# The first pair's x on ScalarE's DMA queue, and the second stack filled earlier

**Profiler page.** One profiled execution on the slowest core, in us unless ns is written; L12 is line 12 of the kernel. 1 busy time (PEld: TensorE's weight loads), 2 busy tenths in 40 slices (PEclk: granted clock), 3 DMA queues, 4 the chain that ended last, 5 costly groups with the idle time before them and its releaser, 6 DMA issues.

```text
span 220.7 us, 4082 instructions; the slowest of 8 cores (219.8 to 220.8 us)
## 1 busy us (share of the span) xinstructions
PE 211.6 (96%) x1322; PEld 189.8 (86%) x1322; DVE 158.1 (72%) x252; ACT 113.7 (52%) x214; POOL 108.0 (49%) x100
## 2 busy tenths in 40 slices
PE   7799899999999999999999999999999999999992
PEld 7699686998888999999899889999899889989982
DVE  1457799998999368955699439954799549852871
ACT  3456559673456445353474545552475545651432
POOL 3745874338907708471946455670946356400000
PEclk9999999999999999999999999999999999999999
DMA  7999952884102890288107841099108660461114
GB/s 141 258 277 303 289 152 34 216 254 120 62 9 51 218 284 14 46 235 271 74 0 214 199 160 48 11 265 284 62 1 204 164 255 3 94 205 37 48 48 143
DMA packets 14579, 31.74 MB, mean 144 GB/s; under 512 B 2144, under 2 KB 2400, under 8 KB 14560
## 3 DMA queue, kind: packets, MB, share of 16 engines
q1 hardware_dynamic: 11088, 20.98, 31.7%
q0 software_dynamic: 3328, 10.50, 18.7%
q10 hardware_dynamic: 144, 0.02, 0.1%
HBM read 23.09 MB, written 8.39 MB: 143 GB/s over the span
## 4 chain that ended last, share of the span: by engine, by line
PE 73%; DVE 4%; issue 2%; ACT 1%; ACTq 0%; DVEq 0%
PE acc_a L1125 21%; PE acc_c L1144 16%; PE acc_b L1144 15%; PE z_ps L1321 8%; PE z_ps L1349 3%; PE acc_c L1125 3%; PE acc_b L1125 3%; PE acc_a L1305 2%; PE acc_a L1144 1%; DVE m_lo L840 1%; PE acc_c L1112 1%; PE acc_a L1112 1%; DVE chain L861 1%; DVE m_raw L833 1%; DVE u_rest L874 1%
## 5 line engine op out<-in xcount | busy, mean ns | idle before, releaser
L896 DVE SCALAR_TENSOR_TENSOR b_now<-b_raw,b_now 64x1024 fp32r<-64x1024 f32 x16 | 23.5, 1468 | 9.7 <-ACT b_now L635 9.3
L1125 PE MATMUL acc_a<-m_lo,left_hi 128*128 128x512 f32 x76 | 29.7, 391 | 0.0
L635 ACT ACTIVATE b_now<-b_raw 128x1024 fp32r<-128x1024 f32 x16 | 18.4, 1155 | 19.3 <-PE z_ps L1349 18.3
L1125 PE MATMUL acc_a<-m_hi,left_hi 128*128 128x512 f32 x72 | 28.3, 393 | 0.0
L1125 PE MATMUL acc_a<-m_hi,left_lo 128*128 128x512 f32 x72 | 28.2, 391 | 0.0
L812 DVE TENSOR_TENSOR left_lo<-x_in,left_hi 128x512 fp32r<-128x512 f32 x32 | 24.0, 763 | 2.5 <-ACT left_hi L556 1.8
L434 POOL DMA_INDIRECT a_raw<-a_rows,rows x16 | 18.9, 1181 | 12.5 <-DVE m_quad L880 6.2
L1144 PE MATMUL acc_c<-m_quad,left_hi 128*128 128x288 f32 (+1 forms) x120 | 24.8, 288 | 0.1
L1144 PE MATMUL acc_c<-m_quad,left_lo 128*128 128x272 f32 (+1 forms) x120 | 24.5, 286 | 0.0
L1144 PE MATMUL acc_c<-m_lo,left_hi 128*128 128x256 f32 x120 | 24.1, 282 | 0.0
L434 POOL DMA_INDIRECT b_raw<-b_rows,rows x16 | 20.0, 1248 | 7.9 <-DVE b_now L896 4.8
(11 more groups left out here) (173 smaller groups left out, 504.2 us busy)
## 6 DMA issues: line engine op xcount, KB each, us to landing
x_in<-x SPq DMA_DIRECT2D x32, 256.0 KB
out<-z_out SPq DMA_DIRECT2D x27, 256.0 KB, 2.4
m_raw<-wt SPq DMA_DIRECT2D x8, 256.0 KB, 5.9
m_raw<-wt SPq DMA_DIRECT2D x4, 512.0 KB, 11.1
out<-s_sum SPq DMA_DIRECT2D x4, 256.0 KB
a_raw<-a_rows,rows POOLq DMA_INDIRECT x16
g_raw<-w,rows POOLq DMA_INDIRECT x16
b_raw<-b_rows,rows POOLq DMA_INDIRECT x16
```

What stands on the lines that cost most here:

```text
L635: nc.scalar.activation(b_now[:, s, :], b_raw[:, s, 0:O], ACT.Copy, scale=b_raw[:, s, O:O + 1]).then_inc(b_hi_ready[s], 1)
L896: nc.vector.scalar_tensor_tensor(low, b_raw[P // 2:P, s, 0:O], b_raw[P // 2:P, s, O:O + 1], low, ALU.mult, ALU.subtract)\
L1125: done = mm(to, part[:, n % LEFT_RING, k, :], side[:, k, :], start=starts and k == 0 and part is left_hi and side is hi, stop=k == KH - 1 ...
```

**Old kernel.**

- time, median of 3: 223.43 us (223.34 to 223.67)
- profiled execution: 223.08 us, span 220.7 us
- spans of the 8 cores: 219.8 to 220.8 us
- TensorE busy: 211.6 us (96%)
- VectorE / ScalarE / GpSimd busy: 158.1 / 113.7 / 108.0 us
- `ids` landed, VectorE's first instruction starts: 3.97 us
- ScalarE's function table load: 1.17 to 2.45 us
- each DMA issue of SyncE at the start: about 0.43 us

**Task.**

```python
# x: (128, 128, 1024); w: (8, 128, 128); W: (1024, 1024); A: (8, 16, 1024); Bm: (8, 1024, 16)
x = x + einsum('bct,bcd->bdt', x, w[subjects])
H = einsum('btd,od->bto', x, W)
xa = einsum('btd,brd->btr', x, A[adapters])
delta = einsum('btr,bor->bto', xa, Bm[adapters]) * scalings[adapters][:, None, None]
x = x + (H + delta)
```

**Patch.** The four x blocks of the first pair are issued by ScalarE, A11 ahead of the `ids` transfer and the other three behind it. SyncE issues only B11 before its wait for `a_started`, then B21, B12, B22 and the x of the second pair. In ScalarE's first pair `fill_stack(1, 0)` comes ahead of `split_left(5)`, and in VectorE's ahead of `split_left(4)` and `split_quads(0, 1)`.

```diff
+        def fetch_x(eng, name, g):
+            eng.dma_start(x_block(name), x[g, BLOCKS_X.index(name)].rearrange("p k c -> p (k c)")).then_inc(x_landed[name], 16)
...
@@ block.sync
-            load_x("A11", 0)
-            load_m("B11", 0)
-            load_m("B11", 1)
-            load_x("A21", 0)
-            load_m("B11", 2)
-            load_m("B11", 3)
-            load_x("A12", 0)
+            for h in range(4):
+                load_m("B11", h)
 
             sp.wait_ge(a_started, 2)
             for h in range(4):
                 load_m("B21", h)
-            load_x("A22", 0)
             for name in ("B12", "B22"):
@@ block.scalar
+            fetch_x(act, "A11", 0)
             act.dma_start(ids[:, :], tokens).then_inc(ids_landed, 16)
+            for name in ("A21", "A12", "A22"):
+                fetch_x(act, name, 0)
...
                 split_left(4)
                 split_quads(0, 1)
+                fill_stack(1, 0)
                 split_left(5)
-                fill_stack(1, 0)
                 split_u("C12", 0)
```

More of the change, by code:

```diff
@@ L349, in wait_u_free, with fetch_m @@
                 wait_over(eng, ("B11", "B12")[i - U_RING - 1])
+        def fetch_x(eng, name, g):
+            eng.dma_start(x_block(name), x[g, BLOCKS_X.index(name)].rearrange("p k c -> p (k c)")).then_inc(x_landed[name], 16)
+        def fetch_m(eng, name, h):
+            i, j = int(name[1]) - 1, int(name[2]) - 1
+            a, b = PIECES[name][h]
+            eng.dma_start(m_piece(name, h), wt[i, j, a // HK, :, a % HK * HALF:(a % HK + b - a) * HALF].rearrange("p (k c) -> p k c", k=b - a))\
+               .then_inc(m_landed[name][h], 16)
         block = ctx.enter_context(nc.Block())
@@ L362, in load_x @@
                         sp.wait_ge(sum_ready[{"A11": "S3", "A12": "S4", "A21": "S3", "A22": "S1"}[name]], turn(g - 1))
-                sp.dma_start(x_block(name), x[g, BLOCKS_X.index(name)].rearrange("p k c -> p (k c)")).then_inc(x_landed[name], 16)
+                fetch_x(sp, name, g)
             def load_m(name, h):
[L366 to L369, removed]
+                fetch_m(sp, name, h)
             def store_z(name, g):
```

**After the run.** The edit cost 1.1% of the run time.

The changed kernel takes 226.77 us (median of 9 runs, 225.66 to 229.75). The ratio to the kernel before, on the same chip, is 1.0111 with a 95% interval of 1.007 to 1.0153: it is slower by about 2.5 us (0.0111 x 224).

What follows compares the result with a forecast made beforehand. Weight arrival, above all B12's second half, was taken to bound TensorE, with VectorE tight until about 50 us. Transfers 0.5 us, stack 0.1 us, first wait nothing: 223.43 - 0.6 gives about 222.9 us, range 222.2 to 223.8 us.

Steps and rivals of the forecast that it cites:

- the delay of the ids: On ScalarE's queue the ids come behind A11, so A's gathers and SyncE's wait end some 0.5 to 1 us later.
- Issued bytes as a cushion: The 2 MB issued before SyncE's wait would cover most of its later end at 300 GB/s; perhaps a short gap opens.
- strongest way to the slower side: Gap at 5.25 us stays, later ids open up to 0.7 us ahead of B21: 224.0 us; slower by over 0.2%: 0.16.
- the idle stretch at 5.25 us: Transfer engines at 1 tenth and 36 GB/s from 5.25 to 6.0 us; with the slice before, about 1.1 us lost.
- the arrival of B12 governs: TensorE's 0.63 us wait for B12's second half governs; an earlier B11 alone would only lengthen the wait at 25.52 us.
- The wait that was left out: At the start, ScalarE's first copy moves back about 0.4 us, hidden by warm-up matmuls; VectorE's wait for ids was not counted.
- The expected gain from a second queue: Issuing x and B11 together on two queues fills about half of the 1.1 us lost around 5.25 us: 0.5 us gained.
- The term of 0.5 us: The gain counted from transfers, by a second queue filling half of the low stretch around 5.25 us.
- The prediction's 0.1 us: Second stack filled about 0.9 us sooner removes TensorE's 0.26 us wait at 34.53 us; half counted, as VectorE is tight.

**Why the prediction failed.**

**Main cause.** The change put the 17 KB of ids behind 256 KB of x on ScalarE's queue, with B11 running on SyncE's queue at the same time. The ids were used at 7.97 us instead of 3.97 us. GpSimd's gathers of A's rows need them, and the second ended at 11.10 instead of 7.43 us. SyncE issues B21 only then, at 11.14 instead of 7.45 us, so on seven of eight cores the transfers had a hole (share 0.38 to 0.59 between 10 and 12.5 us), and GpSimd's last addition to B12, which is issued behind B21, ended there at 24.4 to 25.8 us instead of 21.4 to 23.1 us. With the ids alone made late in the kernel before, the time rose by the ratio 1.0213 (1.0134 to 1.0293), where the change's own is 1.0111 (1.007 to 1.0153). With the ids put back ahead of x in the changed kernel it took 224.99 and 224.56 us instead of 226.77: the last addition to B12 ended at 21.4 to 23.1 us again, while the first product was as late as in the changed kernel and the clock fell on as many cores.

**The step that failed: the delay of the ids.** The prediction put the end of the gathers "some 0.5 to 1 us later". It was 3.7 us (7.43 to 11.10 us). The estimate counted the issue and put ScalarE's first copy, the first use of A11, 0.4 us later. In fact A11 itself, sharing the transfer engines with B11, was first read at 7.04 us instead of 3.78 us, 3.3 us later, and the ids came behind it. The Trainium skill, "DMA: Bandwidth & Descriptors", section "Queues, rings and completion order", says that each transfer engine goes round robin between its queue rows, packet by packet. By that rule a block is no longer first because it is first on its own queue; the trace agrees, with A11's first use 3.3 us later though it was still issued at 0.74 us.

**Issued bytes as a cushion.** The prediction had 2 MB in flight cover most of a late B21, with a gap of up to 0.7 us at worst and 224.0 us for it. The transfers' share between 10 and 12.5 us fell to 0.38 to 0.59 on seven of eight cores, so about 1.0 to 1.6 us of 2.5 us went unused. Of the prediction's strongest way to the slower side, the new gap ahead of B21 came and its size was missed; its other half, that the idle stretch at 5.25 us stays, did not come. The reading that the arrival of B12 governs, and not the first products, held: the one core of the changed kernel with that addition ended at 22.5 us took 219.8 us in spite of a late first product and a fallen clock.

**The wait that was left out.** The profile of before showed VectorE's first instruction released by the ids at 3.97 us. The prediction carried only the gathers into its sum, not this, and held that the warm-up matmuls hide what is late at the start. They ended at 6.63 us and the first product started at 9.67 us, after a wait of 3.04 us. This was wrong but cheap: with the ids ahead of x the first product came at 8.89 to 10.50 us, no earlier, since A11 was late in their place, and the kernel was still about 2 us faster. At most about 1 us is left for it.

**The expected gain from a second queue.** The idle stretch at 5.25 us was filled, and yet hardly more bytes had moved by 7.5 us: over the eight cores 158 GB/s on average against 153. The Trainium skill, on the same page, section "Issuing engines are not separate DMA queues", says that issuing from several engines only saves the time it takes to initiate a transfer; the two rates agree. The term of 0.5 us was not seen: with the ids first, A11 back on SyncE's queue and three x blocks on the second, there was no hole in the transfers and the kernel took 224.80 and 223.81 us, no less than the kernel before (222.44 to 224.74).

**The stack.** Filling the second stack earlier was to remove its wait of 0.26 us. With this new order alone in the kernel before, the wait went, as forecast, and 0.24 us appeared for B's rows some 4 us later. The ratio was 0.9987 (0.9942 to 1.0032). The prediction's 0.1 us can't be told from nothing.

**The clock was not forecast, and isn't needed for the loss.** TensorE fell to 1.2 GHz in its first wait or within 1.0 us of its end on seven of eight cores (two matmuls in 0.43 us instead of 0.24 us). With the warm-up lengthened from 13 to 22 matmuls the clock stayed at 2.4 GHz between 7.5 and 15 us on seven of eight cores, and the time stayed at 226.8 us, since TensorE then waited for B21 (1.21 and 0.80 us on one core). One such execution took 226.74 us with no core's mean clock below 0.996. Curing the clock gave nothing and bringing B12 back gave about 2 us. It isn't shown to be free either: with the ids first, A11 back on SyncE's queue and no hole, the five cores that lost it took 221.0 to 222.3 us and the other three 219.0 to 220.5 us. How the remaining 1 us or less is shared between the late first product, the clock and x beside B11 stays open.

**What to carry to other kernels.**

A small transfer on which an engine's first instruction or an index gather hangs goes ahead of every large one on its queue, and the price of its delay is to be followed along every engine that waits for it, up to the last transfer that it holds back. A transfer first on its queue did not arrive first here once another queue ran beside it: splitting the loads over two queues changed who got the bandwidth, so it is worth trying to have nothing large in flight beside what is needed first. A late first product and a fallen clock catch the eye in a trace and cost here the smaller part of the time at most; a variant that kept them and brought only the weights back showed it.

**What the runs showed of the hardware.**

- 17 KB issued at 1.18 us, behind 256 KB on the same queue and with 1 MB on the other, were used at 6.63 to 8.70 us. Issued first at 0.74 us but with all else unchanged they were used at 4.30 to 5.55 us, and alone on their queue, with one queue of large transfers beside it, at 3.70 to 4.31 us.
- Taking away SyncE's wait for the gathers, so that the weights queue without a break, moved the use of A's gathered rows from 13.00 to 17.98 us on the slowest cores. Here the gathers suffered beside a deep queue of large transfers, and a hole of about 1 to 1.6 us was the cheaper choice: 226.8 us with it, 230.4 us without.
- The clock fell on core 5 of the changed kernel 0.3 us after a wait of 1.91 us, but stayed at 1.00 on core 1 after one of 1.70 us, and on core 3 of the variant with A11 back on SyncE after one of 2.98 us. On core 6 of the kernel before it fell at 11.3 us, 1.7 us after a wait of 2.29 us had ended. The length of the wait doesn't settle it alone, and the fall can come well after the wait.
